# ACT's square roots move in among the table tiles, block-diagonal node weights are applied as blocks, and 21 unread matmuls stand ahead of the first node step

## What was changed

Three edits, in four places.

1. ACT's roots of batch n no longer stand ahead of the table tiles of batch n-1, but behind the first four of them (`t == 4`). In step 0, which has no tiles, they stay where they are.
2. The weights of the first node step are kept as blocks: `Wpa` 64 by 64, `Wpb` 96 by 96, `W3a` 64 by 128, `W3b` 96 by 192. The transposes are cut at column 64 instead of 128, each preceded by `settle` (a no-operation on the queue), ACT's copies follow them, and each of the two matmuls of a tile writes its own columns instead of both adding into all of them. The packed weights are 480 columns narrower, and DVE scales `W3a` in one operation instead of two.
3. DVE's scaling by head is 8 wide operations per batch (all 7 tiles at once) instead of 28 narrow ones.
4. PE begins the first node step with 21 f32 matmuls of 96 rows by 320 columns into bank 7, which nothing waits for and nothing reads; they wait for nothing either.

```diff
@@ preparation, ACT @@
+                    def roots(m):
+                        act.wait_ge(varred, m.n * 2 + 2)
+                        act.activation(stat_s[:, :], stat_s[:, :], ACT.Sqrt)
+                        act.activation(stat_v[:, :], stat_v[:, :], ACT.Sqrt).then_inc(rooted, 1)
...
-                        if m is not None:
-                            act.wait_ge(varred, m.n * 2 + 2)
-                            act.activation(stat_s[:, :], stat_s[:, :], ACT.Sqrt)
-                            act.activation(stat_v[:, :], stat_v[:, :], ACT.Sqrt).then_inc(rooted, 1)
                         if a is None:
+                            roots(m)
                             continue
                         need(act, tab_out[a.q], 32 * (a.n // 2))
                         for t in range(U + 1):
+                            if t == 4 and m is not None:
+                                roots(m)
@@ preparation, DVE @@
-                    ch.link(dve.tensor_scalar(wt("W3a")[0:64], wt("W3a")[0:64], 0.125, None, ALU.mult))
-                    ch.link(dve.tensor_scalar(wt("W3a")[64:128], wt("W3a")[64:128], 32.0 ** -0.5, None, ALU.mult))
+                    ch.link(dve.tensor_scalar(wt("W3a"), wt("W3a"), 0.125, None, ALU.mult))
@@ first node step, DVE @@
-                    def by_head(buf, t, f):
-                        ch.link(dve.tensor_tensor(buf[:, t, 0:S].rearrange("p (h c) -> p h c", h=H),
...
-                    for t in range(U):
-                        by_head(a, t, ea)
-                        by_head(c, t, ec)
+                    for buf, f in ((a, ea), (c, ec)):
+                        by_head = buf[:, :, 0:S].rearrange("p t (h c) -> p t h c", h=H)
+                        ch.link(dve.tensor_tensor(by_head, by_head, rep(f[:, :, :], 3, 16), ALU.mult))
+                        for x in range(3):
+                            by_head = buf[:, :, S + C * x:S + C * x + C].rearrange("p t (h c) -> p t h c", h=H)
+                            ch.link(dve.tensor_tensor(by_head, by_head, rep(f[:, :, :], 3, 8), ALU.mult))
@@ first node step, ACT @@
-                    act.activation(buf[t % 2][:, 0:P], banks[t % 2][:, 0:P], ACT.Copy)
-                    act.activation(buf[t % 2][0:C, P:], banks[t % 2][0:C, P:2 * P], ACT.Copy).then_inc(done, 1)
+                    act.activation(buf[t % 2][0:S, 0:P], banks[t % 2][0:S, 0:P], ACT.Copy)
+                    act.activation(buf[t % 2][0:V, P:], banks[t % 2][0:V, P:2 * P], ACT.Copy).then_inc(done, 1)
@@ first node step, PE @@
-                    pe.transpose(banks[t % 2][:, 0:P], x[m.q][:, t, 0:P], ident[:, :])
-                    pe.transpose(banks[t % 2][0:C, P:2 * P], x[m.q][:, t, P:D], ident[:, :]).then_inc(T, 1)
+                    settle(pe)
+                    pe.transpose(banks[t % 2][0:S, 0:P], x[m.q][:, t, 0:S], ident[:, :])
+                    pe.transpose(banks[t % 2][0:V, P:2 * P], x[m.q][:, t, S:D], ident[:, :]).then_inc(T, 1)
...
-                            pe.matmul(o, turned[k % 2][:, 0:P], wt("Wpa"), start=True, stop=False)
-                            pe.matmul(o, turned[k % 2][0:C, P:], wt("Wpb"), start=False, stop=True)\
+                            pe.matmul(o[:, 0:S], turned[k % 2][0:S, 0:P], wt("Wpa"), start=True, stop=True)
+                            pe.matmul(o[:, S:D], turned[k % 2][0:V, P:], wt("Wpb"), start=True, stop=True)\
...
-                            pe.matmul(o[:, 0:2 * D], turned2[k % 2][:, 0:P], wt("W3a"), start=True, stop=False)
-                            pe.matmul(o[:, 0:2 * D], turned2[k % 2][0:C, P:], wt("W3b"), start=False, stop=True)\
+                            pe.matmul(o[:, :, 0:S], turned2[k % 2][0:S, 0:P],
+                                      wt("W3a").rearrange("p (i d) -> p i d", d=S), start=True, stop=True)
+                            pe.matmul(o[:, :, S:D], turned2[k % 2][0:V, P:],
+                                      wt("W3b").rearrange("p (i d) -> p i d", d=V), start=True, stop=True)\
...
+                for _ in range(3 * U):
+                    pe.matmul(banks[7][:, 0:320], wt("W1a", 96)[:, 0:P], wt("W1a", 96)[:, 0:160].unsqueeze(1)
+                              .broadcast_to([96, 2, 160]), start=True, stop=True)
                 batches(pe, NB, step)
@@ weights on the host @@
-    po[:64, :64] = L0["Wps"]
...
-    parts["Wpa"], parts["Wpb"] = po[:P], po[P:]
...
-    parts["W3a"], parts["W3b"] = w3[:P], w3[P:]
+    parts["Wpa"], parts["Wpb"] = L0["Wps"], z(96, 96)
...
+    parts["W3a"] = np.concatenate([L1["Wl1_0"], L1["Wsc0"]], axis=1)
+    parts["W3b"] = np.concatenate([node_rows(L1["Wl1_1"]), node_rows(L1["Wsc1"], False)], axis=1)
```

More of the change, by code:

```diff
@@ L1353, in _ @@
                 dve.wait_ge(loaded, 16)
-                MERGE_LINKS, NORM_LINKS = 14 + 4 * U, 3 + 6
+                MERGE_LINKS, NORM_LINKS = 14 + 8, 3 + 6
                 def merge(m):
@@ L1505, in project2 @@
                             need(pe, tabbed, m.n * U + max(k - 2, 0))
-                            o = banks[(2, 3, 7)[k % 3]]
-                            pe.matmul(o[:, 0:2 * D], turned2[k % 2][:, 0:P], wt("W3a"), start=True, stop=False)
-                            pe.matmul(o[:, 0:2 * D], turned2[k % 2][0:C, P:], wt("W3b"), start=False, stop=True)\
+                            o = banks[(2, 3, 7)[k % 3]][:, 0:2 * D].rearrange("p (i d) -> p i d", d=D)
+                            pe.matmul(o[:, :, 0:S], turned2[k % 2][0:S, 0:P],
+                                      wt("W3a").rearrange("p (i d) -> p i d", d=S), start=True, stop=True)
+                            pe.matmul(o[:, :, S:D], turned2[k % 2][0:V, P:],
+                                      wt("W3b").rearrange("p (i d) -> p i d", d=V), start=True, stop=True)\
                                 .then_inc(proj2, 1)
@@ L1929 @@
     parts["adot"] = np.broadcast_to(adot_row.reshape(1, AL), (P, AL))
-    po = z(160, 160)
-    po[:64, :64] = L0["Wps"]
+    parts["Wpa"], parts["Wpb"] = L0["Wps"], z(96, 96)
     for x in range(3):
-        po[np.ix_(64 + C * x + np.arange(C), 64 + c3 + x)] = L0["Wpv"]
-    parts["Wpa"], parts["Wpb"] = po[:P], po[P:]
-    w3 = z(160, 320)
-    w3[:64, :64], w3[:64, 160:224] = L1["Wl1_0"], L1["Wsc0"]
-    w3[64:, 64:160], w3[64:, 224:] = node_rows(L1["Wl1_1"]), node_rows(L1["Wsc1"], False)
-    parts["W3a"], parts["W3b"] = w3[:P], w3[P:]
+        parts["Wpb"][np.ix_(C * x + np.arange(C), c3 + x)] = L0["Wpv"]
+    parts["W3a"] = np.concatenate([L1["Wl1_0"], L1["Wsc0"]], axis=1)
+    parts["W3b"] = np.concatenate([node_rows(L1["Wl1_1"]), node_rows(L1["Wsc1"], False)], axis=1)
     parts["Wfc2"] = L1["Wfc2"]
```

## What the kernel has to compute

```python
s_n, v_n = equiv_layernorm(node)                      # two statistics per node, two roots
msg = (s_n @ Ws_src)[src] + (s_n @ Ws_dst)[dst]       # the same for v_n; two tables of 160 columns
...                                                   # edge work, softmax by target node, sums agg_s, agg_v
out0 = node + concat(agg_s @ Wps, agg_v @ Wpv)        # per node: scalars with scalars, vectors with vectors
x = layernorm(x + out0)
f0, sc0 = x0 @ Wl1_0 * a, x0 @ Wsc0 * a               # layer 1, x0 = the 64 scalars
f1, sc1 = x1 @ Wl1_1 * a, x1 @ Wsc1 * a               # x1 = the 96 vector values
...                                                   # edge work of layer 1, mean by target, second layernorm
```

## The kernel as it stood

| | us |
|---|---|
| median of 3 runs (9231.83 to 9250.73) | 9249.35 |
| the profiled execution | 9250.18 |
| its span | 9248.4 |
| preparation, about | 18 to 425 |
| edge loop of layer 0, about | 425 to 5795 |
| first node step, about | 5876 to 6452 |
| edge loop of layer 1, about | 6452 to 8880 |

### Profiler output for the unedited kernel

The page is one execution under the profiler, slowest core; times in us unless marked ns, Lnnn a source line. Parts: engine busy times, 40 slices in busy tenths (PEclk is TensorE's granted clock), DMA queues, the critical chain, the costliest instruction groups (busy, mean ns, idle before and its releaser), DMA issues. The chain is left out here.

```text
span 9248.4 us, 209408 instructions
## 1 busy us (share of the span) xinstructions
PE 7784.8 (84%) x45252; PEld 6111.2 (66%) x45667; DVE 8057.7 (87%) x20388; ACT 6311.6 (68%) x18922; POOL 6616.1 (72%) x5684
## 2 busy tenths in 40 slices
PE   4588888888888888888888888499999999999945
PEld 2388888888888888888888887244555555555534
DVE  5599999999999999999999999454888888888845
ACT  3388888888888888888888888222566666666621
POOL 5587777777777777777777776431777777777756
PEclk9999999999999999999999999555999999999977
DMA  5634444444444444444444443211666666666643
GB/s 184 171 107 111 111 111 111 112 111 111 111 110 111 110 111 110 111 110 111 110 111 110 112 110 97 93 46 35 214 218 218 224 220 221 219 220 225 224 126 93
DMA packets 975534, 1267.13 MB, mean 137 GB/s; under 512 B 256627, under 2 KB 713398, under 8 KB 973558
## 3 DMA queue, kind: packets, MB, share of 16 engines
q0 software_dynamic: 268448, 460.88, 20.4%
q10 hardware_dynamic: 368448, 488.98, 15.0%
q1 hardware_dynamic: 338582, 316.64, 11.7%
HBM read 735.00 MB, written 530.81 MB: 137 GB/s over the span
## 5 line engine op out<-in xcount | busy, mean ns | idle before, releaser
L706 POOL DMA_INDIRECT feat<-src_table,e_pack x1664 | 2203.4, 1324 | 705.4 <-issue 501.5
L1582 POOL DMA_INDIRECT m_gs<-conv_table,m_pack x1664 | 1780.3, 1070 | 746.5 <-issue 532.3
L706 POOL DMA_INDIRECT feat_d<-dst_table,e_pack x1664 | 1931.9, 1161 | 507.2 <-issue 493.7
L1656 ACT ACTIVATE m_orow<-bank 128x384 f32<-128x384 f32 x1664 | 816.6, 491 | 794.2 <-PE bank L1707 782.9
L1707 PE MATMUL bank<-m_mid,m_eq 128*128 128x384 f32 x3328 | 1291.4, 535 | 0.0
L1032 PE MATMUL bank<-ident,stg 128*128 128x128 f32 (+1 forms) x4992 | 749.2, 309 | 267.7 <-DVE stg L746 267.7
L1707 PEld LDWEIGHTS bank<-m_mid,m_eq 128*128 128x128 f32 x3328 | 648.7, 205 | 481.1 <-issue 193.0
L925 ACT ACTIVATE st<-bank 128x512 f32<-128x512 f32 (+1 forms) x1248 | 670.5, 592 | 429.3 <-PE bank L1032 334.6
L954 PE MATMUL bank<-ha,eq 128*128 128x164 f32 x3328 | 636.1, 339 | 340.5 <-issue 338.0
L1032 PEld LDWEIGHTS bank<-ident,stg 128*128 128x128 f32 (+1 forms) x4992 | 640.0, 154 | 370.9 <-DVE stg L746 365.6
L1015 PE MATMUL bank<-W,prods 96*128 96x168 f32 x3328 | 862.9, 341 | 9.7 <-issue 7.0
(11 more groups left out here) (307 smaller groups left out, 20774.8 us busy)
## 6 DMA issues: line engine op xcount, KB each, us to landing
agg<-m_orow ACTq DMA_DIRECT2D x832, 384.0 KB
agg<-orow ACTq DMA_DIRECT2D x416, 336.0 KB
e_drow<-in_dst_flat SPq DMA_DIRECT2D x416, 256.0 KB
e_xs<-rbf_parts SPq DMA_DIRECT2D x832, 48.0 KB
m_xs<-rbf_parts SPq DMA_DIRECT2D x832, 48.0 KB
feat<-src_table,e_pack POOLq DMA_INDIRECT x1664
feat_d<-dst_table,e_pack POOLq DMA_INDIRECT x1664
m_gs<-conv_table,m_pack POOLq DMA_INDIRECT x1664
```

The costliest lines, as they stand in the source:

```text
L706: pool.indirect_dma_start(out=out[:, j, 0:D], out_offset=None, in_=table, in_offset=bass.IndirectOffsetOnAxis(ap=idx[s][:, col + j:col + j ...
L1582: pool.indirect_dma_start(out=gs[s][:, j, :], out_offset=None, in_=conv_table, in_offset=bass.IndirectOffsetOnAxis(ap=idx[s][:, j:j + 1], ...
L1656: act.activation(orow[q][:, :, j, :], banks[3 + j][:, 0:AGG1].rearrange("p (h c) -> p h c", h=2), ACT.Copy)\
```

## Forecast, written ahead of the run

TensorE at 1.2 GHz was taken to bound the first node step, a ring between ACT and DVE the preparation. 9250.2 - 129 (matmul blocks) - 60 (roots) gave 9061 us, other edits 0; range 9005 to 9125.

## Measured

Faster: a run takes 1.5% less time than it did.

The changed kernel takes 9111.48 us (median of 4 runs, 9098.06 to 9111.87); beside it the kernel before took 9250.04 (4 runs). The ratio is 0.9846 with a 95% interval of 0.9834 to 0.9858. The forecast of 9061 named 189 us; 139 came, inside the range.

A forecast was written before the change was run, and what follows sets the result against it.

The forecast's parts named there:

- The bound of the node step, and its clock: First node step: TensorE is the bound, at a granted clock of 0.50 (1.2 GHz); turn 37.75 us, forecast 28.4.
- rival b: First node step runs at 2.4 GHz after the unread matmuls; turn 22 us, total 8969 us; chance 0.07.
- The rule on warming: Skill's rule: a continuously busy TensorE gets full clock, matmuls beforehand warm it; the node step would run at 2.4 GHz.
- The project tile: First node step, PE: a project tile falls from 1.98 to 1.56 us, priced by 160 fewer columns in each of two instructions.
- rival d: First node step: weight loads, not columns, set project's pace; tile stays 1.98 us, total 9102, inside the range; no separate chance.
- What is late next: First node step: turn becomes 28.4 us; DVE with 21.5 us of work and POOL with 15.3 don't take over.
- The known seam: Node step, turn's seam: PE waits for ACT to copy out the first two transposes; seam forecast 2.8 us, before 2.54.
- The 21 matmuls: Start of the first node step: 28.6 us of unread matmuls hidden in PE's idle time, any clock won lost again; gain 0.
- The wide scaling: First node step, DVE: scaling by head gains 0.9 to 1.6 us per batch, 0 to 3 in the stage; taken as 0.
- The roots: Preparation: ACT's 7.19 us wait for the variance goes, POOL's rounds (10.4 us) are late next; -60 us, ends 0 and -89.
- Rival (a): Preparation: POOL and the transfers keep its pace, only the node step gains; total 9121 us; chance 0.12.
- Rival (c): First node step: wide scaling operations run badly on DVE, turn 54 us, total 9400 us; chance 0.01.

The follow-up runs named there:

- table_first: Changed kernel with DVE making a batch's first table ahead of the next batch's last scaling; 9079.68 us, ratio 0.9818 to the kernel before.
- six_gathers: Changed kernel with six gathers instead of seven in each search round from the third of each level on; 9078.83 us, ratio 0.9815.
- hold_clock: Changed kernel with node-step root one copy later, 54 unread matmuls before the first transposition, 16 more in batches 0 and 1, 4 in later ones; 9087.60 us, ratio 0.9809.

## Review

### Why the prediction was right and wrong

**The bound of the node step, and its clock: held.** PE paces it before and, but for the new stop, after, at 0.50. No turn ran near 22 us (rival b). The rule on warming weighed in the prediction (the Trainium skill, "TensorE: Matmul & The Clock Gate", section "Why this matters for your kernels") held for the warming: with 54 matmuls the clock was 1.00 at the first transposition. For a TensorE kept busy by transpositions and short f32 matmuls it did not hold: 0.57 at 49.81 of 50 us busy. The sentence on transposes that the prediction sets beside it would fit this too; no run here has the short matmuls without the transposes.

**The project2 tile: held**, 2.09 us, although the row it came from carried a clock record of 1.00.

**The project tile: mis-sized.** The price per column gave 1.56 us; measured 1.71. Taking 160 columns away saved 0.38 us and not 0.53, most likely because two weight loads of 309 ns are longer than the matmuls of 64 columns. That is 0.15 x 7 = 1.05 us a turn, 15 us in the stage. The bound for this case, 1.98 (rival d), held. The price per column was drawn down to widths for which I had no row.

**"What is late next": failed for DVE.** I compared means, 21.5 us of work in a turn of 28.4. The mean is right (160.12 / 8 = 20.0), but DVE's order puts the next batch's normalisation ahead of the first table, and a PE that is 9.66 us faster arrives there first. The normalisation in turn waits for PE's project of the same turn, so DVE's idle time lies where it doesn't help. `table_first` shows what the order costs: 21.4 us. The known seam is shorter than I allowed: a turn has 30.2 - 7 x (2.09 + 1.71) = 3.6 us beside its tiles, of which 1.66 are the new stop, so about 1.9 for the old seam against 2.8 forecast. The net is +0.8 us a turn. Both terms, 14 x 1.05 + 12 x 0.8 = 24 us, turn -129 into -105; measured -109.

**The 21 matmuls: gain 0 held, their length did not** (14.6 us for 28.6, since the clock rose under them and fell again).

**The wide scaling: held**: 1.38 us per batch inside the forecast 0.9 to 1.6, worth 2.5 us in the stage. Rival (c) is out.

**The roots: mechanism held, size missed.** The wait for the variance went, and the steps fell to between 22 and 23 us. But POOL's round, for which I allowed 10.4 us, takes 11.3. I had started from one round of 9.5 us, where the mean without waits was already 10.8 in the kernel before; the gathers grew a little besides (mean 1.19 us against 1.13 in the first level). Index copies are not the reason there: copies of up to 1.41 us stand in both kernels, and their mean is 0.35 us against 0.30. The second level starts at 191.07 instead of 182, the last round at 337.11 instead of 319: 18 us. The 5 us by estimate at the end did not come either, but the forecast had already lowered 61 + 5 to 60 for the traffic. That leaves -43. Rival (a), POOL keeping the pace, was true in the first level with another size: `six_gathers` gives 23.5 us back for one gather in seven. In the second level DVE's comparison stands just behind it.

**The layer-1 loop: missing from the sum.** I took an unedited stage as fixed. It came out 14.5 us longer, and it moved by up to 50 us between kernels that run the same instructions in it. The forecast had no term for this. That the total still fell inside the range owes as much to the width of the range as to the two terms; the middle was 50 us off.

The missing 50 us are then 17 (POOL's round and the end), 20 (project tiles and the new stop, less what the seam gave back), and 14.5 (the loop); the last 1.2 us lie the other way in the two untouched stages.

### What to carry to other kernels

When an engine gets faster, walk its new time line against the *order* of each other engine's work, not against its mean: a table behind 8 us of normalisation stops a fast PE although DVE has a third of the turn free. Follow the round trip too: a stage can be short of neither engine and still wait for both in turn. For short f32 matmuls don't carry a price per column below the widths it was read at: here 64 columns cost 0.61 us where columns alone gave 0.21, near the price of the two weight loads (0.31 us each at 1.2 GHz). Take the length of a repeated piece from all its repeats less their waits, and not from one of them. Compare stage by stage before crediting an edit: two of the whole-kernel differences here (narrow scaling, earlier border transfers) were mostly made by a loop that neither edit touches.

### What the runs showed of the hardware

The clock record may read 1.00 where transposes start 0.21 us apart, the pace they keep at 0.50 (preparation); in `hold_clock`, where the record reads 1.00 in the node step, they start 0.11 us apart (5863.63 and 5863.74). So the spacing of known instructions is the better witness. In the layer-1 loop the granted clock falls to 0.50 between 61 and 85 times in kernels with the same instructions, at about 1.8 us each. On POOL the same copy of 7 columns takes between 0.19 and 1.4 us in the preparation, in the kernel before as in the changed one; what decides is open.
